# The first layer of a two-layer vision tower reordered on all engines, with the stages of a group up to seven turns apart

### What is the reference?

```python
h = _L0_tok_ref(x, L0_tok_W, L0_tok_b)              # patches @ W + b
h = concatenate([cls_tok, h], axis=1)               # (32, 37, 256)
h = h + _L0_attn_ref(_layernorm(h), ...)            # q.k + q.dist + k.dist, softmax, values, out, layernorm
h = h + _L0_ffn_ref(_layernorm(h), ...)             # causal attention, then top-2 of 8 experts
h = h + _L1_attn_ref(_layernorm(h), ...)            # cosine attention without softmax
h = h + _L1_ffn_ref(_layernorm(h), ...)             # grouped-query attention, then top-2 of 8 experts
```

### What was edited?

Layer 0 is written out as 18 turns (11 groups and 7) without a loop. In turn t TensorE, VectorE, ScalarE, GpSimd and the queue each go through a new fixed order, in which a group's stages lie up to seven turns apart: embedding, projections and key distances of group t; query distances, their trip through DRAM and the scores of group t - 1; softmax and context of rel for t - 2; its output and the input of causal for t - 3; causal's projections and scores for t - 4, its softmax for t - 5, its context and output for t - 6, and its router for t - 7. What outlives a turn is kept in the per-group tensors H and SRC in place of single buffers. PSUM banks are assigned anew, which brings new waits between stages. The scores use four row tiles of 32 rows, with keys spread over two heads (128x222 for each half) and two additions instead of one; maximum and subtraction of a group come a turn after its additions. The special tail for the last causal group goes, and its place is taken by the last turns. Of the removed code only short pieces are shown; the functions before stand above.

```diff
-        TURN0_LINKS, TURN0_POOL = 17, 4
+        TURNS0 = GROUPS + 7
...
+        for L in (a1, a2):
+            L["kB32"] = L["kB"][:].rearrange("p c t h -> p (c t h)")[:, 0:CT * TOK * H32]\
+                .rearrange("p (c t h) -> p c t h", c=CT, h=H32)
...
+            def patches_in(n):
+                if n > 0:
+                    sp.wait_ge(s_tok, n)
+                    sp.dma_start(patches_flat, A["xT"][n].rearrange("p k t -> p (k t)")).then_inc(s_patch, 16)
...
+            def distances_out(n, i, way):
+                sp.wait_ge(s_qe, 4 * n + (2 if way == "k" else 4))
                 after(sp, s_relsum, n)
...
+                sp.dma_start(rel_scratch[way], qe_all[:, i, :]).then_inc(s_qe_out[i], 16)
+            def distances_in(n, i, way):
+                sp.wait_ge(s_qe_out[i], 16 * (n + 1))
+                after(sp, s_relsum, n)
+                if way == "q":
+                    after(sp, a1["s_added"], n)
+                src = rel_scratch[way]
...
+            def first_layer(t):
+                if in_work(t):
+                    patches_in(t)
+                if in_work(t - 1):
+                    distances_out(t - 1, 1, "k")
+                    values_out(a1, t - 1)
+                    distances_out(t - 1, 0, "q")
+                    distances_in(t - 1, 1, "k")
+                    distances_in(t - 1, 0, "q")
+                    values_in(a1, t - 1)
+                if in_work(t - 5):
+                    values_in(a2, t - 5)
+                if in_work(t - 4):
+                    values_out(a2, t - 4)
             sp.dma_start(patches_flat, A["xT"][0].rearrange("p k t -> p (k t)")).then_inc(s_patch, 16)
             load(embed_loads, s_wtok)
             load(rel_loads, s_const)
             load(causal_loads, s_rest)
-            first_layer(0, f3=False)
+            first_layer(0)
+            first_layer(1)
             load(late_loads, s_rest)
+            first_layer(2)
             load_expert(sp, m0, 0, 0, s_weights[0])
             load_expert(sp, m0, 1, 1, s_weights[1])
...
+            for t in range(3, TURNS0):
+                first_layer(t)
...
             def scores(L, n):
+                pe.wait_ge(L["s_qM"], n + 1)
+                for c in range(CT):
+                    pe.wait_ge(L["s_kB"], CT * n + c + 1)
+                    for j in range(PER):
+                        for g in range(QUARTERS):
+                            dst = banks8[0:TOK, L["first"][g // 2] + g % 2, 0:SEQ * DIST]\
+                                .rearrange("p (k h) -> p k h", h=DIST)[:, :, c * H32:(c + 1) * H32]
+                            rows_ = slice(g * ROWS32, (g + 1) * ROWS32)
+                            last = nc.tensor.matmul(dst, L["qM"][rows_, c, j, :],
+                                                    L["kB32"][rows_, c, j * SEQ:(j + 1) * SEQ, :],
+                                                    start=(j == 0 and c == 0), stop=(j == PER - 1 and c == CT - 1),
+                                                    skip_group_check=True)
+                last.then_inc(L["s_s_psum"], 1)
...
+            def first_layer(t):
+                if in_work(t - 3):
+                    after(pe, a1["s_added"], t - 1)
+                    output(a1, t - 3, "a")
+                if in_work(t - 4):
+                    project(a2, t - 4, "f")
+                    after(pe, a1["s_qT"], t)
+                    project_once(a2, t - 4, "f")
+                if in_work(t - 7):
+                    after(pe, s_qe, 4 * (t - 1) + 2, 4 * GROUPS)
+                    rows_T0(t - 7, router0_psum)
+                if in_work(t - 1):
+                    after(pe, a1["s_v2"], t)
+                    after(pe, a1["s_stat2"], t - 2)
+                    after(pe, s_qe, 4 * (t - 1) + 1, 4 * GROUPS)
+                    distances(t - 1, 1)
+                if in_work(t - 6):
+                    after(pe, s_qe, 4 * (t - 1) + 2, 4 * GROUPS)
+                    after(pe, a2["s_v_moved"], V_MOVES * (t - 5), V_MOVES * GROUPS)
+                    contexts(a2, t - 6)
+                if in_work(t - 7):
+                    logits0(t - 7, router0_psum)
+                if in_work(t):
+                    after(pe, s_qe, 4 * (t - 1) + 3, 4 * GROUPS)
+                    embed(t)
+                if in_work(t - 2):
+                    after(pe, a2["s_qM"], t - 3)
+                    after(pe, s_qe, 4 * (t - 1) + 3, 4 * GROUPS)
+                    transpose_probs(a1, t - 2)
+                if in_work(t - 4):
+                    after(pe, s_lg, t - 6)
+                    after(pe, a2["s_cT"], t - 5)
+                    after(pe, s_qe, 4 * t, 4 * GROUPS)
+                    scores(a2, t - 4)
+                if in_work(t - 2):
+                    after(pe, a1["s_v_moved"], V_MOVES * (t - 1), V_MOVES * GROUPS)
+                    contexts(a1, t - 2)
+                if in_work(t - 6):
+                    after(pe, a1["s_stat"], t + 1)
+                    output(a2, t - 6, "f")
+                if in_work(t - 5):
+                    after(pe, a1["s_pT"], t - 1)
+                    after(pe, a2["s_v2"], t - 3)
+                    transpose_probs(a2, t - 5)
+                if in_work(t - 1):
+                    after(pe, a2["s_added"], t - 3)
+                    after(pe, a1["s_cT"], t - 1)
+                    scores(a1, t - 1)
+                if in_work(t):
+                    after(pe, a2["s_added"], t - 3)
+                    transpose_in(a1, t)
+                if in_work(t - 3):
+                    after(pe, a2["s_pT"], t - 4)
+                    transpose_in(a2, t - 3)
+                if in_work(t):
+                    after(pe, a2["s_pT"], t - 4)
+                    project(a1, t, "a")
+                    after(pe, a2["s_stat2"], t - 5)
+                    project_once(a1, t, "a")
+                    after(pe, a1["s_added"], t)
+                    distances(t, 0)
             pe.wait_ge(s_wtok, 16)
             pe.wait_ge(s_patch, 16)
             hold_clock(bank[6], 8, wtok[:, 0:2, :].rearrange("p k e -> p (k e)"))
             pe.wait_ge(s_const, 16 * N_CONST)
...
+            for t in range(TURNS0):
+                if t == 3:
+                    pe.wait_ge(s_rest, 16 * N_REST)
+                first_layer(t)
             rank(m0)
...
+            hold_clock(bank[6], 8)
...
+            def first_layer(t):
+                if in_work(t - 3) and t - 3 < EXPERTS:
+                    empty_slots(t - 3)
+                if in_work(t - 1):
+                    distances(t - 1, (0, 1))
+                    queries_kept(a1, t - 1, "a_bq")
+                if in_work(t - 2):
+                    exps(a1, t - 2)
+                if in_work(t - 1):
+                    values_kept(a1, t - 1)
+                if in_work(t - 4):
+                    keys_kept(a2, t - 4, "f_bk")
+                if in_work(t - 7):
+                    normed_T(t - 7, router0_psum)
+                if in_work(t - 1):
+                    distances(t - 1, (2, 3))
+                if in_work(t - 7):
+                    rows_kept(a2, t - 7, t - 7)
+                if in_work(t - 1):
+                    spread_queries(a1, t - 1)
+                if in_work(t - 4):
+                    queries_kept(a2, t - 4, "f_bq")
+                if in_work(t - 6):
+                    ctx_T(a2, t - 6, "f_bv")
+                if in_work(t - 2):
+                    probs_T(a1, t - 2)
+                if in_work(t - 4):
+                    values_kept(a2, t - 4)
+                if in_work(t - 2):
+                    ctx_T(a1, t - 2, "a_bv")
+                if in_work(t - 5):
+                    probs_T(a2, t - 5)
+                if in_work(t):
+                    copy_in(a1, t)
+                if in_work(t - 3):
+                    copy_scaled(a2, t - 3, "f")
+                if in_work(t - 4):
+                    exps(a2, t - 4)
+                if in_work(t):
+                    keys_kept(a1, t, "a_bk")
             act.wait_ge(s_const, 16 * N_CONST)
             act.wait_ge(s_zeroed, 1)
             act.wait_ge(s_padded, 1)
...
+            for t in range(TURNS0 - 1):
+                first_layer(t)
+            gate_exps()
+            first_layer(TURNS0 - 1)
             empty_chunks()
...
             def keys(L, n):
+                for c in range(CT):
+                    dve.wait_ge(L["s_kT"], CT * n + c + 1)
+                    nc.vector.tensor_tensor(
+                        L["kB32"][:, c], L["kT"][:, c, :, None].to_broadcast([128, TOK, H32]),
+                        head_of_row32[:, None, :].to_broadcast([128, TOK, H32]), ALU.mult).then_inc(L["s_kB"], 1)
...
-            def shift(L, n, extra):
+            def by_quarter(t, part):
+                return t.rearrange("p (g k h) -> p g k h", g=QUARTERS, h=DIST)[:, 2 * part:2 * part + 2]
+            def scores_in(L, n, extra):
                 dve.wait_ge(L["s_s_psum"], n + 1)
```

(143 more changed lines are left out.)

312 lines of the change are left out of this document (44 added, 268 removed).

### What does the profiler show before the change?

One profiled execution on the slowest core, in us unless ns is written; L12 is line 12 of the kernel. 1 busy time (PEld: TensorE's weight loads), 2 busy tenths in 40 slices (PEclk: granted clock), 3 DMA queues, 4 the chain that ended last, 5 costly groups with the idle time before them and its releaser, 6 DMA issues.

```text
span 1029.9 us, 17994 instructions
## 1 busy us (share of the span) xinstructions
PE 810.0 (79%) x6160; PEld 635.3 (62%) x6161; DVE 459.7 (45%) x1144; ACT 336.1 (33%) x753; POOL 233.7 (23%) x368
## 2 busy tenths in 40 slices
PE   5547588887886668897988878799999987699950
PEld 3435466766675544686877764677777774277730
DVE  3232666767676553110011112488878755211124
ACT  0223344444444321222222331345555541012101
POOL 1110222222222126000000003223434213500054
PEclk9668789898888787898999998799999988899985
DMA  5774455555554042133033333000000000225522
GB/s 212 210 242 114 116 157 163 155 155 154 153 153 103 21 161 83 39 111 119 31 124 131 126 129 112 17 10 18 9 13 10 1 1 28 71 87 182 176 83 78
DMA packets 84593, 104.41 MB, mean 101 GB/s; under 512 B 54248, under 2 KB 66136, under 8 KB 81764
## 3 DMA queue, kind: packets, MB, share of 16 engines
q1 hardware_dynamic: 78868, 77.33, 25.1%
q0 software_dynamic: 5376, 12.87, 3.9%
q10 hardware_dynamic: 304, 13.63, 3.5%
HBM read 75.16 MB, written 43.50 MB: 115 GB/s over the span
## 4 chain that ended last, share of the span: by engine, by line
PE 43%; issue 25%; DVE 12%; POOL 8%; DMA 5%; ACT 3%; SPq 2%; DVEq 1%; POOLq 0%; ACTq 0%
PE banks L860 7%; PE banks L848 6%; PE banks L611 4%; PE banks L900 4%; PE banks L908 4%; PE banks L639 3%; PE banks L946 3%; POOL XS_dram L2083 2%; PE banks L971 2%; PE banks L670 2%; DMA sb_x_rows<-XS_dram 2%; PE banks L954 1%; PE banks L649 1%; PE banks L978 1%; PE banks L661 1%
## 5 line engine op out<-in xcount | busy, mean ns | idle before, releaser
L860 PE MATMUL banks<-sb_x_T,sb_w_up 128*128 128x256 f32 (+1 forms) x448 | 99.0, 356 | 15.4 <-issue 13.4
L1258 ACT ACTIVATE sb_mid<-banks,sb_b_up 128x256 f32<-128x256 f32 x112 | 52.7, 473 | 141.2 <-PE banks L860 141.2
L860 PEld LDWEIGHTS banks<-sb_x_T,sb_w_up 128*128 128x128 f32 x448 | 79.7, 198 | 28.6 <-issue 18.9
L848 PE MATMUL banks<-sb_w_dn,sb_mid 128*128 128x256 f32 x368 | 96.9, 384 | 0.0
L1833 DVE TENSOR_SCALAR sb_x_T<-banks,sb_cols 128x256 f32<-128x256 f32 x30 | 14.9, 537 | 159.1 <-issue 149.2
L848 PEld LDWEIGHTS banks<-sb_w_dn,sb_mid 128*128 128x128 f32 x368 | 67.6, 193 | 7.6
L595 PE MATMUL banks<-sb_mats 128*128 128x512 f32 (+1 forms) x142 | 65.5, 605 | 0.0
L611 PE MATMUL banks<-sb_causal_xT,sb_mats 128*128 128x111 f32 x352 | 48.8, 297 | 14.5 <-ACT sb_causal_xT L1080 9.6
L611 PEld LDWEIGHTS banks<-sb_causal_xT,sb_mats 128*128 128x128 f32 x352 | 45.3, 208 | 19.3 <-issue 11.8
L2107 POOL DMA_DIRECT2D XS_dram<-sb_y_rows x14 | 10.1, 719 | 199.8 <-DVE sb_y_rows L1847 184.7
L2083 POOL DMA_INDIRECT XS_dram<-sb_SRC,sb_slot x44 | 42.1, 957 | 40.7 <-issue 40.7
(11 more groups left out here) (293 smaller groups left out, 1648.8 us busy)
## 6 DMA issues: line engine op xcount, KB each, us to landing
sb_w_up<-in_e_w SPq DMA_DIRECT2D x8, 1024.0 KB, 5.3
sb_w_dn<-in_e_w SPq DMA_DIRECT2D x8, 1024.0 KB, 7.7
scratch_k<-sb_mid SPq DMA_DIRECT2D x11, 511.0 KB, 3.3
scratch_q<-sb_mid SPq DMA_DIRECT2D x11, 511.0 KB, 3.5
sb_w_up<-in_g_w SPq DMA_DIRECT2D x8, 512.0 KB, 4.3
sb_w_dn<-in_g_w SPq DMA_DIRECT2D x8, 512.0 KB, 5.1
sb_x_rows<-XS_dram SPq DMA_DIRECT2D x15, 256.0 KB, 2.6
sb_x_rows<-in_xT SPq DMA_DIRECT2D x11, 333.0 KB, 3.0
```

The costliest lines, as they stand in the source:

```text
L848: return nc.tensor.matmul(bank[5 + t][:, 0:E], mid[:, f, t * TILE:(t + 1) * TILE], w_dn[b][:, f * E:(f + 1) * E], start=(f == 0), stop=(f ...
L860: last = nc.tensor.matmul(bank[f % RING][:, 0:n * TILE], w_up[b][:, at:at + 128], x_T[:, c, 0:n * TILE], start=(c == 0), stop=(c == CT - 1))
L1258: nc.scalar.activation(mids[0][:, f, :], bank[f % RING][:, 0:STEP], ACT.Gelu, bias=b_up[b][:, f:f + 1])\
```

### What were the times without the change?

| | before |
|---|---|
| median of 3 runs | 1030.42 us (1029.94 to 1034.33) |
| the profiled execution's own time | 1031.56 us |
| its span | 1029.9 us |
| busy: PE, DVE, ACT, POOL | 810.0, 459.7, 336.1, 233.7 us |
| mean granted TensorE clock | 0.88 |

### Did it help?

New time over old: 0.961, so faster.

| | before | after |
|---|---|---|
| median | 1032.38 us (4 runs, 1029.94 to 1041.38) | 997.12 us (4 runs, 987.52 to 1005.95) |
| ratio | | 0.961, 95% interval 0.950 to 0.972 |
| profiled execution: own time, span | 1031.56, 1029.9 us | 1000.75, 999.1 us |
| mean granted clock | 0.88 | 0.88 |

A forecast was written before the change was run, and what follows sets the result against it. Turns should fall to the busiest engine, TensorE, about 20 us plus distance-chain waits: 22 us. Group 10's sum at 258 and five 11 us draining turns start routing near 313, not 371.22: 58 us off 1030.4 gives 972, range 945 to 1004.

The forecast's parts named there:

- turns of 20 us: Layer 0's full turns at 20 us each in place of 22: the kernel would take about 945 us.
- a chain of engines waiting for one another: Layer 0's loop: no engine full, TensorE busy 32.55 us of 40, with 8.3 us from query distances' issue to their sum.
- the 26.7 us that the prediction read: Gap between two distance sums on GpSimd in the old loop, 211.99 to 238.69, taken as one turn.
- The tiles' saving: Scores of layer 0: four row tiles take at most half of two score stages of 1.77 us, leaving about 20 us TensorE.
- A turn of 22 us: Each full turn of layer 0 in the new order: about 20 us of TensorE work plus waits.
- the distance chain: Distance products' trip through DRAM, closing once a turn; as strongest counter-case it keeps turns at 26.7 us, kernel 1060 us.
- The start: Beginning of layer 0: group 1's distance sum comes near 60 us instead of 70.84, as the first turn awaits no softmax.
- nine turns of 22 us: From group 1's distance sum near 60 us to that of group 10 at 258 us.
- The drain: Five draining turns after group 10's sum, without rel's distances, estimated 11 us each: routing starts near 313 us, not 371.22.
- What lies behind routing: Placing rows and the mixtures, after layer 0: stays as it was.

### Why the prediction held, and which of its terms were off

Forecast was 972 us within 945 to 1004; measured were 997 us, a ratio of 0.961 (0.950 to 0.972). Direction and range held, but the gain of the medians, 35 us, is 60% of the 58 us that were forecast, and the 972 us themselves (a ratio of 0.943) lie outside the interval. The lower end of the range does not come out of the forecast's own terms either: with turns of 20 us they add up to 954 us, not 945.

**The cause of the gain is the new order.** The prediction said that no engine was full and that a turn was a chain of engines waiting for one another, which stages of older groups would fill. That held: from one distance sum to the next the eight turns took 27.2 us on average before and 22.4 after (the 26.7 us that the prediction read was a single gap), and the stretch shrank by 38.7 us, more than the whole gain of the profiled spans (30.8 us). From the start to routing, TensorE's time without work fell from 107.3 to 81.4 us and its busy time from 263.9 to 254.1. Two other parts of the change do not carry the gain. The old order with its loops written out was 0.9% slower than before (ratio 1.009, 1.004 to 1.014), and the new order with scores on two row tiles of 64 rows had the same ratio as the whole change (0.961, 0.955 to 0.967), although a score stage then took 1.77 us in place of 1.40. The PSUM banks and the buffers per group that the order needs were not tried apart from it.

**The tiles' saving was put too high.** The prediction let four row tiles halve the two score stages. They took 0.79 of the time of two tiles, 0.37 us less for a score stage of the first attention, and with two tiles of 64 rows in the new order the kernel took 992.5 us, no longer than with four: the saving is not what the time hangs on.

**A turn of 22 us was right as a number, but not for the reason given, so that the match is luck.** The prediction allowed for about 20 us of TensorE work plus waits of the distance chain, the trip of the distance products through DRAM. TensorE's busy time was 18.7 us a turn, and 17.6 with the zero fills (zeros written into the first mixture's slots for rows) taken out of these turns. Without the fills the turns took 18.9 us, at a granted clock of 0.99 and TensorE busy 93%; so the distance chain, where nothing delays its transfers, fits into less than 22. The 3.4 us between 18.9 and 22.4 come from the fills, 1.3 MB each on ScalarE's queue, which the prediction never mentioned.

The fills cost by delaying transfers that the new order needs as they land. For groups 6 and 8 a fill was issued 2 to 3 us ahead of the patches, which then took 8.7 and 10.2 us to land; TensorE waited 4.3 and 5.0 us for them, and the embedding behind the wait took 5.3 and 5.4 us in place of 2.8, at a granted clock of 0.52 in place of 1.00, which is the lower of TensorE's two clock levels (1.2 in place of 2.4 GHz). In the turns behind these the key distances, one half of the distance products, were issued 2.8 us behind a fill and took 9.1 and 9.3 us on their way to DRAM, against 3.3 before. The Trainium skill ("DMA: Bandwidth & Descriptors", section "Queues, rings and completion order") says that the SyncE and the ScalarE queue each own one ring on each of the same 16 DMA engines, which go round the rings packet by packet; the trace agrees that the two queues share, since a transfer issued on the one took 8.7 us behind a fill on the other, and no embedding of groups 4 to 10 waited for patches once the fills were gone. It does not show the order of the packets.

With the patches issued ahead of the value transfers, and the fills left where they were, no embedding from group 3 on waited for patches: the eight turns took 20.9 us and the kernel 984.6 us (ratio 0.948, 0.939 to 0.957, which overlaps the change's interval). So the late patches carry about 1.5 of the 3.4 us; the key distances, which still took up to 9.2 us, carry part of the rest, and how much was not tried.

The fills did not hurt the old order: with them moved out of its loop, its turns took 26.9 us against 27.2. There the patches of the next group were issued 9.7 us behind a fill and 24 us ahead of their use, and landed within 3.7 us. The new order issues them at the end of a turn, behind the value transfers, for use in the middle of the next, about 7 us later where nothing holds them up (161.35 to 168.37). Whether it is the distance from the fill or the slack that spares the old order was not tried apart.

**The start.** The prediction put the distance sum of group 1 near 60 us; it came at 60.8. But it then counted nine turns of 22 us, and the first of them took 32.7 us, as long as the same step before, which the prediction had read. The patches of group 3 stood in the queue behind 4 MB of expert weights, a zero fill was issued 2 us behind them, they took 17.3 us to land, and GpSimd's order puts the sum of group 2 behind that group's normalisation. No single transfer is the cause: with the fills moved away the patches took 11.2 us and the turn 26.3; with the patches ahead of the weights it took 34.3, as the key distances then stood behind the weights and took 15.6 us. This turn is 10.7 us of the shortfall; the eight turns behind it are 2.9 us over.

**The drain was mis-sized.** From the last distance sum to routing 55 us were forecast, and 63.1 were measured, 13.0 more than before. The stretch as a window, before and then after:

```profile
321.14:371.22 50.08, 33.53 (x328) 27.07 (x327) 28.28 (x64) 17.79 (x45) 10.36 (x20) 0.78 0.28 93
```

```profile
272.36:335.42 63.06, 45.79 (x594) 37.02 (x594) 38.45 (x101) 25.04 (x63) 11.05 (x24) 0.74 0.15 43
```

TensorE is busy 45.8 us in place of 33.5 and without work 17.3 in place of 16.6: the drain is longer by busy time, not by waits. Part of that is more work in the stretch, as the kernel before starts to route with the softmax and output of the last causal group still ahead, and the new order does not; with its scores on two row tiles, as before, the new order has 546 matmuls there against 328. Part is the clock: an output projection that mostly takes 1.12 us in the turns takes 1.92 to 2.05 there in all but the last group. How the 12.3 us split was not tried.

**What lies behind routing did not quite stay as it was**: 5.0 us more in the profiled execution. It is not steady: in three other runs of the new order this part took 655.9 to 659.9 us, against 663.7 here and 658.7 before. 0.8 and 10.7 us for the start, 2.9 for the eight turns, 8.1 for the drain and 5.0 here are 27.5 us, which is, up to rounding, the difference between the 58.2 us forecast and the 30.8 us by which the profiled span shrank.

### What carries over to other kernels?

When stages are spread over more turns, list every transfer and how far ahead of its use it was issued before and is issued after: an order that packs the engines can turn transfers that nobody waited for into waits, and bulk transfers that were nearly free can become dear, as the fills did here (0.3 us a turn in the old order, 3.4 in the new). Moving the bulk transfers helps only if the place they go to has slack; here fills moved behind the turns brought 32.8 us up to the last distance sum (27.4 of them in the eight turns) and took 23.6 back in the drain. Moving one delayed transfer out of the way can put another in its place, as the key distances showed when the patches went ahead. A deeper pipeline should be priced as its full turns, the turns that fill it, and a drain that holds the work moved into it, each from its own rows.

### What did the runs show of the hardware that was not expected?

- A zero fill of 1.3 MB on ScalarE's queue made 333 KB of patches on SyncE's queue, issued 2 to 3 us later, take 8.7 and 10.2 us to land, and 511 KB of key distances, issued 2.8 us later, 9.1 and 9.3 us; without a fill close ahead, in the loop of before, these transfers took up to 3.7 and 3.3 us.
- A wait of TensorE of 4.3 us was followed by an embedding of 12 matmuls at half rate (5.31 us against 2.82); the granted clock over that embedding was 0.52, and over the eight turns 0.93 with three such waits and 0.99 without them.
- The old order written out in place of its loops was 0.9% slower, its turns 29.3 us in place of 27.2 with TensorE's busy time unchanged.
